# The moments of the normalised sums taken by VectorE's statistics operation in every step, in place of ScalarE's squares and copies

## The diff under test

ScalarE's pass `sums` (a square and a copy of each tile, each with an accumulated sum, and a small combination) is dropped. `sum_stats`, so far used behind step 31 alone, now runs in all steps on VectorE: in live steps between the two products and the two sums of the rotation in, in the others between the rotation out and the rotation in. The result's variance is then put together by `tile_stats` and `variance`, which the last pairs already used, in place of `result_stats`. TensorE's feed-forward products wait for `r_stats` in every step. Tensors and semaphores that are no longer used are gone.

```diff
@@ feed_forward (TensorE)
-                if pair > PAIRS[TAIL_AT]:
-                    pe.wait_ge(r_stats, 2 * (pair - PAIRS[TAIL_AT]) - 1 + k)
-                else:
-                    pe.wait_ge(summed_up, 2 * pair + k + 1)
+                pe.wait_ge(r_stats, 2 * pair + k + 1)
@@ ScalarE
-            def sums(pair):
-                if pair:
-                    act.wait_ge(eps_ready, pair)
-                if pair >= 2:
-                    act.wait_ge(var_ready, pair - 1)
-                for k in range(2):
-                    tile = 2 * pair + k
-                    act.wait_ge(t_done, tile + 1)
-                    nc.scalar.activation(square[:, k, :], feed_bank(pf, pu, pair, k), ACT.Square,
-                                         accum_out=square_sum[:, k:k + 1]).then_inc(squared, 1)
-                    nc.scalar.activation(copied[:, k, :], feed_bank(pf, pu, pair, k), ACT.Copy,
-                                         accum_out=plain_sum[:, pair % 2, k:k + 1]).then_inc(summed_up, 1)
-                act.wait_ge(squared, 2 * pair + 2)
-                act.wait_ge(summed_up, 2 * pair + 2)
-                nc.scalar.activation(eps_term[:, pair % 2, :], square_sum[:, :], ACT.Identity, scale=EPS / H,
-                                     bias=eps_2[:, 0:1]).then_inc(eps_ready, 1)
...
-                sums(PAIRS[q])
@@ VectorE
-            def rotate_in(q):
+            def turn_in(q):
...
                 V.tensor_tensor(prod[:, :, :], u, wide(d, 0), ALU.mult)
                 V.tensor_tensor(u, u, wide(d, 1), ALU.mult).then_inc(in_products, 1)
+
+            def inputs_in(q):
+                visit = HALVES[q].visit
+                u = banks(in_banks(q))
                 dve.wait_ge(in_products, q + 1)
...
+            def rotate_in(q):
+                turn_in(q)
+                inputs_in(q)
...
-            def result_stats(pair):
-                for k in range(2):
-                    tile = 2 * pair + k
-                    dve.wait_ge(ff_done, tile + 1)
-                    V.bn_stats(stats[:, k, :], feed_bank(pf, pu, pair, k)).then_inc(w_stats, 1)
-                for k in range(2):
-                    dve.wait_ge(w_stats, 2 * pair + k + 1)
-                    op = V.bn_aggr(mv[:, k, :], stats[:, k, :])
-                op.then_inc(w_moments, 1)
-                dve.wait_ge(w_moments, pair + 1)
-                dve.wait_ge(eps_ready, pair + 1)
-                if pair:
-                    dve.wait_ge(shift_ready, pair)
-                mean = plain_sum[:, pair % 2, :]
-                V.scalar_tensor_tensor(out=mean_term[:, :], in0=mean, scalar=-EPS / H / H, in1=mean,
-                                       op0=ALU.mult, op1=ALU.mult)
-                V.tensor_tensor(var_e[:, :], mv[:, :, 1], eps_term[:, pair % 2, :], ALU.add).then_inc(var_parts, 1)
-                V.tensor_scalar(neg_mean[:, :], mv[:, :, 0], -1.0, None, ALU.mult)
-                dve.wait_ge(var_parts, pair + 1)
-                V.tensor_tensor(var[:, :], var_e[:, :], mean_term[:, :], ALU.add).then_inc(var_ready, 1)
...
             def sum_stats(pair):
-                late = pair - PAIRS[TAIL_AT] - 1
                 for k in range(2):
                     dve.wait_ge(t_done, 2 * pair + k + 1)
                     V.bn_stats(stats_r[:, k, :], feed_bank(pf, pu, pair, k)).then_inc(r_stats, 1)
                 for k in range(2):
-                    dve.wait_ge(r_stats, 2 * late + k + 1)
+                    dve.wait_ge(r_stats, 2 * pair + k + 1)
                     op = V.bn_aggr(mv_r[:, k, :], stats_r[:, k, :])
                 op.then_inc(r_moments, 1)
-                dve.wait_ge(r_moments, late + 1)
+                dve.wait_ge(r_moments, pair + 1)
                 for k in range(2):
                     op = V.tensor_scalar(r_var[:, pair % 2, k:k + 1], mv_r[:, k, 1:2], EPS, eps_2[:, 0:1],
                                          ALU.mult, ALU.add)
...
             for q in range(LEAD, TAIL_AT + 1):
                 if live(q):
-                    rotate_in(q)
+                    turn_in(q)
+                    sum_stats(PAIRS[q])
+                    inputs_in(q)
                     scan(q)
                     rotate_out(q)
                 else:
                     scan(q)
                     rotate_out(q)
+                    sum_stats(PAIRS[q])
                     rotate_in(q)
-                result_stats(PAIRS[q])
+                tile_stats(PAIRS[q], 0)
+                tile_stats(PAIRS[q], 1)
+                variance(PAIRS[q])
```

More of the change, by code:

```diff
@@ L198, in build @@
         r = sb("r", [HB, W])
-        square, copied = sb("square", [2, H]), sb("copied", [2, H])
         res = sb("res", [TB, H])
-        square_sum, plain_sum, eps_term = sb("square_sum", [2]), sb("plain_sum", [2, 2]), sb("eps_term", [2, 2])
         stats = sb("stats", [2, 6])
@@ L205, in build @@
         stats_r, mv_r, r_var = sb("stats_r", [2, 6]), sb("mv_r", [2, 2]), sb("r_var", [2, 2])
-        mean_term = sb("mean_term", [2])
-        var_e = sb("var_e", [2])
         var = sb("var", [2])
@@ L251, in build @@
         s_hi_ready, s_lo_ready, r_ready = sem("s_hi_ready"), sem("s_lo_ready"), sem("r_ready")
-        t_done, squared, summed_up, eps_ready = map(sem, ("t_done", "squared", "summed_up", "eps_ready"))
-        ff_done, w_stats, w_moments, var_parts, var_ready = map(sem, (
-            "ff_done", "w_stats", "w_moments", "var_parts", "var_ready"))
+        t_done = sem("t_done")
+        ff_done, w_stats, w_moments, var_ready = map(sem, ("ff_done", "w_stats", "w_moments", "var_ready"))
         rstd_ready, shift_ready = sem("rstd_ready"), sem("shift_ready")
@@ L1065, in wide @@
                 return tab[:, d, c:c + 1, :].to_broadcast([P, 2, T])
-            def rotate_in(q):
-                visit = HALVES[q].visit
-                d = visit[2]
+            def turn_in(q):
+                d = HALVES[q].visit[2]
                 u = banks(in_banks(q))
@@ L1182, in variance @@
                 dve.wait_ge(w_moments, pair + 1)
-                dve.wait_ge(r_term, pair - PAIRS[TAIL_AT])
-                dve.wait_ge(shift_ready, pair)
+                dve.wait_ge(r_term, pair + 1)
+                if pair:
+                    dve.wait_ge(shift_ready, pair)
                 for k in range(2):
```

## What the kernel has to compute

```python
y = s5(x, fwd) + flip(s5(flip(x), bwd))      # Bu = x @ B.T; scan over L; gelu(real(xs @ C.T) + D * x)
x = layernorm(x + y)                         # (s - mean) / sqrt(var + 1e-5)
w = clip(round(weight / scale), -1, 1) * scale   # scale = mean(|weight|)
x = layernorm(x + einsum('bsi,oi->bso', x, w))
```

## Baseline

| what | value |
|---|---|
| median of 3 runs | 542.96 us |
| the profiled execution, its own time | 542.71 us |
| its span | 540.6 us |
| TensorE (PE) busy | 519.4 us, 96% |
| VectorE (DVE) busy | 440.2 us, 81% |
| ScalarE (ACT) busy | 402.2 us, 74% |
| GpSimd (POOL) busy | 443.6 us, 82% |
| granted TensorE clock | 0.998 |
| chain that ended last | PE 68%, DVE 12%, POOL 10%, ACT 5%, issue 4% |

### Profiler output for the unedited kernel

How to read it: one execution, slowest core, us unless ns; L and a number is a source line. 1 busy time by engine, 2 the same in 40 slices (tenths; PEclk the granted TensorE clock), 3 DMA queues, 4 the chain that set the end, 5 groups by cost and what they waited for, 6 DMA issues and landing times.

```text
span 540.6 us, 7103 instructions
## 1 busy us (share of the span) xinstructions
PE 519.4 (96%) x2336; PEld 414.4 (77%) x2336; DVE 440.2 (81%) x679; ACT 402.2 (74%) x639; POOL 443.6 (82%) x265
## 2 busy tenths in 40 slices
PE   9999999979999999999999999999999999899995
PEld 7587777758878888778887888877887887677783
DVE  8999989984798867996878777998679688787584
ACT  3755485586878797778878788787877878788872
POOL 7999687997969797897878889697878966699973
PEclk9999999999999999999999999999999999999999
DMA  7422244343415344332533333253441225331233
GB/s 279 188 78 78 79 135 141 104 165 133 137 48 190 116 156 156 115 119 79 191 121 137 138 142 130 79 182 129 156 156 39 92 105 195 116 118 39 79 118 116
DMA packets 19812, 68.62 MB, mean 127 GB/s; under 512 B 2368, under 2 KB 3392, under 8 KB 15680
## 3 DMA queue, kind: packets, MB, share of 16 engines
q1 hardware_dynamic: 19776, 68.17, 35.3%
HBM read 51.39 MB, written 16.78 MB: 126 GB/s over the span
## 4 chain that ended last, share of the span: by engine, by line
PE 68%; DVE 12%; POOL 10%; ACT 5%; issue 4%; POOLq 0%; DVEq 0%; ACTq 0%
PE py L463 8%; PE py L455 8%; PE py L457 7%; PE pf L501 7%; PE pf L496 6%; PE pu L435 6%; PE pu L425 6%; PE pu L430 6%; PE pf L483 3%; PE pu L419 3%; POOL rstd L922 3%; POOL st_lo L915 2%; DVE pu L1110 2%; POOL s_lo L929 2%; PE pu L501 2%
## 5 line engine op out<-in xcount | busy, mean ns | idle before, releaser
L455 PE MATMUL py<-st_hi,ct_hi 128*128 128x512 f32 x256 | 103.9, 406 | 4.9 <-ACT py L665 4.5
L457 PE MATMUL py<-st_hi,ct_lo 128*128 128x512 f32 x256 | 101.1, 395 | 0.0
L942 POOL TENSOR_TENSOR g<-g 128x1024 f32<-128x1024 f32 x32 | 76.9, 2406 | 22.3 <-ACT g L690 22.2
L942 POOL TENSOR_TENSOR g<-g,x_b 128x1024 f32<-128x1024 f32 x32 | 78.5, 2454 | 14.2 <-ACT g L690 14.2
L915 POOL TENSOR_TENSOR st_lo<-st,st_hi 128x1024 fp32r<-128x1024 f32 x32 | 78.0, 2436 | 13.8 <-ACT st_hi L636 13.8
L690 ACT ACTIVATE g<-py 128x1024 f32<-128x1024 f32 x64 | 65.1, 1018 | 29.2 <-PE py L463 29.2
L929 POOL TENSOR_TENSOR s_lo<-g,s_hi 128x1024 fp32r<-128x1024 f32 x32 | 76.9, 2402 | 11.7 <-ACT s_hi L711 11.7
L665 ACT ACTIVATE py<-x_b,d_sb 128x512 f32<-128x512 f32 x124 | 80.8, 682 | 5.5
L1080 DVE TENSOR_TENSOR prod<-pu,tab 128x1024 f32<-128x1024 f32 x30 | 36.7, 1224 | 57.6 <-PE pu L435 56.6
L463 PE MATMUL py<-st_lo,ct_hi 128*128 128x512 f32 x256 | 70.1, 395 | 1.7 <-POOL st_lo L915 1.7
L636 ACT ACTIVATE st_hi<-st 128x1024 fp32r<-128x1024 f32 x32 | 33.9, 1059 | 46.2 <-PE py L463 46.2
(11 more groups left out here) (165 smaller groups left out, 1090.9 us busy)
## 6 DMA issues: line engine op xcount, KB each, us to landing
x_b<-x_dram SPq DMA_DIRECT2D x29, 1024.0 KB, 4.9
out_dram<-res SPq DMA_DIRECT2D x64, 256.0 KB, 2.0
x_a<-x_dram SPq DMA_DIRECT2D x28, 512.0 KB, 3.6
x_b<-x_dram SPq DMA_DIRECT2D x4, 512.0 KB, 8.3
g<-bt_dram SPq DMA_DIRECT2D x2, 512.0 KB, 5.8
g<-ct_dram SPq DMA_DIRECT2D x1, 1024.0 KB, 9.0
g<-wt_dram SPq DMA_DIRECT2D x1, 1024.0 KB, 12.1
x_a<-x_dram SPq DMA_DIRECT2D x1, 1024.0 KB, 6.9
```

The lines of the kernel that those rows point to most:

```text
L455: nc.tensor.matmul(py[:, k, :], ct_hi[:, 2 * d + c, P * h:P * h + P], st_hi[:, c, :], start=False, stop=False, skip_group_check=True)
L457: nc.tensor.matmul(py[:, k, :], ct_lo[:, 2 * d + c, P * h:P * h + P], st_hi[:, c, :], start=False, stop=False, skip_group_check=True)
L942: nc.gpsimd.tensor_tensor(total, total, other, ALU.add).then_inc(added, 1)
```

## Expected

The prediction took TensorE, busy 96% of the span, to bound the kernel, so only its stops count. 14 live steps x 0.7 us, about 10 us of loss, gave a forecast of 552.5 us, range 545.5 to 560.

## Timing with the edit

Change in run time: +2.2%.

The changed kernel takes 554.81 us (median of 4 runs, 554.63 to 554.98) against 542.93 us before: slower, ratio 1.0219 with a 95% interval of 1.0202 to 1.0237, or 11.9 us. The profiled executions span 553.2 and 540.6 us, at granted clocks of 0.994 and 0.998.

What follows compares the result with a forecast made beforehand.

Steps and rivals of the forecast that it cites:

- ScalarE's passes were not worth anything: Some 3.2 us a step leaves ScalarE outside the loop that stops TensorE, so faster ScalarE buys nothing there.
- VectorE's addition: Two statistics, two aggregations and two small scalings on VectorE, overlapped about 2.0 us; in live steps between input products and variance.
- the loop of each live step grows by 1.9: In the 14 live steps, the loop from input products to next transposes was to grow by about 1.9 us.
- The prices of the single operations: VectorE's new operations: 2 x 0.69 for statistics, 2 x 0.17 for aggregations, 2 x 0.21 us for small scalings.
- the way to no loss at all: VectorE's removed waits (0.7 us, as much again behind) shorten live loops; statistics fit idle time; ends at 540.5 us; faster 0.09.
- the removed waits of the other 8 steps: In steps not live, VectorE's saved wait hides because GpSimd's low parts end no earlier; the mean's square averaged 0.88 us.
- stops alternate: A step starting its transposes late has that slack in the next, so TensorE's stops ahead of transposes alternate.
- a step pays half of its growth, less 0.2 us: Each of 14 live steps pays about half, 0.9 us, less 0.2 us of slack or existing stops: 14 x 0.7.

## Review

### Why the prediction was right, and where its steps missed

The main cause: taking the sum's moments on VectorE lengthens the way from the end of the input products over VectorE, GpSimd and ScalarE to the final pass that frees the feed bank. This loop counts in the 14 live steps alone (those in which VectorE scans the half that it has just rotated in), and TensorE stops ahead of the next transposes for it. That wait grew from 3.0 to 14.1 us, of 12.6 us that the span grew. With the live steps alone put back on ScalarE the kernel took 542.69 us, as before the change (542.89 us beside it); with the live steps alone on VectorE it took 555.12 us, as after it (554.81 us).

- That ScalarE's passes were not worth anything was right, though they were some 2.7 us a step (59.5 us in 22 steps) and not 3.2. ScalarE's idle time ahead of the gelu rose by 74.1 us, more than the work that it gave up. With the passes kept and as much VectorE work added to the live steps the kernel took 557.77 us, no faster than without them.
- That VectorE's addition is about 2.0 us a step and the loop of each live step grows by 1.9 was too much. The prices of the single operations were right (685 ns a statistic, 173 an aggregation, 210 a scaling), but overlapped they added 1.67 us in step 20, between the products and the sums of the rotation. From the start of the rotation to the variance that step grew by 1.69 us (11.79 to 13.48), and step 19 by only 1.18 (12.16 to 13.34). In the five live steps in which an input is split as well, as in step 19, the mean's square, a small VectorE operation that the change dropped, had waited for GpSimd in the loop (it took 0.66 us in step 19 and 0.16 in step 20); the scalings in its place don't. The prediction had put these savings into the other steps only; it named them as the way to no loss at all, and at 0.5 us a step they were too small for that.
- That the removed waits of the other 8 steps would hide behind GpSimd was right: those steps paid 0.2 us and gained nothing, and the final pass came no sooner in them. In step 17 the variance was ready at 238.95 and GpSimd took it up at 242.97, behind its own work.
- That late steps leave slack to the next, so that stops alternate, was right in kind: three live steps in a row stopped for 1.08, 0 and 1.78 us. That a step pays half of its growth, less 0.2 us, together 0.7 us, was too little; the 13 live steps ahead of the transposes of step 31 paid 12.0 us, 0.9 each. The runs of live steps are only two or three long, so what counts is how they end: a run of two paid 1.65 us, about the full growth of its last step, and a run of three 2.9 us: 1.24 for its first step, which had some slack, and 1.65 for its last. The last step had none left even before the change: VectorE goes straight on to a scan beside GpSimd's factor, which took 1.64 us in step 20 and 0.70 in step 19, and TensorE stopped for 0.28 us behind step 20 already.
- The two misses pull against each other: 1.2 to 1.7 us of growth in place of 1.9, and 0.9 us paid in place of 0.7. The sum came out 2.3 us short (552.5 against 554.8 us), within the range; that it came so near is in part luck. (14 x 0.7 us on top of 543.0 is 552.8 us, not 552.5.)
- With one more statistics operation of 0.6 us in every live step the kernel took 562.71 us, and not the 559.6 that the alternation alone gives: TensorE began to wait for the statistics ahead of the feed-forward products too. Of 7.8 us added ahead of the transposes of step 31, 5.9 had reached them in the traced execution.

### What to carry to other kernels

Before work is moved from a busy engine to a less busy one, find the loop that each of them closes: here ScalarE's 59.5 us were outside the loop that stops TensorE, and VectorE's 1.7 us a step inside it, so a busy share of 74% against 81% said nothing of use. Where the same code runs in two kinds of steps, price the loop for each kind; only steps without slack pay. When a step that runs late hands its slack on, count by runs of such steps and not by steps: here a run of two paid once (1.65 us) and a run of three nearly twice (2.9 us).

### What the runs showed of the hardware that was not expected

Small VectorE operations differ in whether they wait for GpSimd. In the kernel before, the mean's square, of 128x2 with both inputs from SBUF, took 0.16 us in step 20 and up to 2.32 us (step 18) while GpSimd worked, 883 ns on average. In step 19 it ended with GpSimd's low part (the sum less its rounded high part), at 269.7:

```profile
267.29 2.40 POOL L929 TENSOR_TENSOR s_lo<-g,s_hi 128x1024 fp32r<-128x1024 f32 x1
...
269.05 0.66 DVE L1150 SCALAR_TENSOR_TENSOR mean_term<-plain_sum 128x2 f32<-128x2 f32 x1
```

The scalings of 128x1 with one such input, which replaced it, average 149 to 210 ns with GpSimd as busy; in step 17 after the change four of them ran from 238.50 to 238.95, inside a GpSimd operation (237.31 to 239.71). The wait did not vanish everywhere: the scan of a waiting half, which reads it from SBUF beside the decay, rose from 1281 to 1668 ns on average between 130 and 430 us, all of it from the four scans of steps 17 and 25, while scans whose data are in PSUM kept 1277 ns. The Trainium skill, "VectorE: DVE Perf Modes", in its section on two Vector instructions with no wait between them, says that an operation with two SBUF tensor inputs reads the second through an interface shared with GpSimd. The trace agrees so far as these operations waited and the scalings of 128x1 did not. One input does not always save an operation from it: in the kernel before, the negated mean, a scaling of 128x2, took 2.38 us in step 29, beside a low part (426.70 to 429.11), and 0.16 us at most in every other step.

It goes the other way as well. In step 17 after the change the two engines took turns: the first scan ended at 240.80, the low part, which had begun at 239.68, at 243.00, and the second scan, which had begun at 240.72, at 244.09. So the low part took 3.32 us, where it took 2.41 in step 20. GpSimd's factor took 1.60 to 1.65 us beside a scan of a waiting half and 0.70 without one.
